# A recommendation tower on one core: tables selected with one fp32 matmul a cell, a tenth table for units 3 to 7, 64 gathered rows in the ring

## What was changed

The tables are loaded straight into one fp32 buffer, `table`, and the 0/1 matrices are fp32 too; each cell is multiplied once, in fp32. The steps that made the upper and lower parts are gone, and with them the staging buffers in `eT` and `gram`. A tenth table (table 6) is loaded later and is selected for units 3 to 7 in place of being gathered, so 616 cells are multiplied in place of 576, and tiles 6 to 15 gather 16 rows each in place of 17. The ring of gathered rows has 64 slots in place of 40, with five sets of landing semaphores in place of three, and the ring of 0/1 matrices four parts in place of three. Two early lots are placed one table later, and the first load of dense features follows the tables.

```diff
-CHOICE = [25, 24, 23, 22, 20, 18, 13, 12, 7]
-PER_UNIT = [9] * 8
+CHOICE = [25, 24, 23, 22, 20, 18, 13, 12, 7, 6]
+PER_UNIT = [9, 9, 9, 10, 10, 10, 10, 10]
...
-ROWS_RING = 40
+ROWS_RING = 64
+
+TILES_AHEAD = 5
 ET_RING = 4
 IDS_RING = 4
-PARTS_RING = 3
+PARTS_RING = 4
...
-        table_hi = sb("table_hi", [P, NS, CELLS, P], F32R)
-        table_lo = sb("table_lo", [P, NS, CELLS, P], F32R)
+        table = sb("table", [P, NS, CELLS, P])
         rows = sb("rows", [P, ROWS_RING, P])
-        onehot = sb("onehot", [P, PARTS_RING, PART, UNIT], F32R)
+        onehot = sb("onehot", [P, PARTS_RING, PART, UNIT])
...
-        raws = [flat[:, k * CELLS * P:(k + 1) * CELLS * P] for flat, count in (
-                    (eT[:, 2:4, :, :, :].rearrange("p t q i f -> p (t q i f)"), 6),
-                    (gram[:, :, :, :, :].rearrange("p b i g q -> p (b i g q)"), 3)) for k in range(count)]
-        RAWS = len(raws)
...
-        landed = [[sem(f"landed{i}_{n}") for n in range(NL)] for i in range(3)]
+        landed = [[sem(f"landed{i}_{n}") for n in range(NL)] for i in range(TILES_AHEAD)]
...
             def load_table(k):
-                if k >= RAWS:
-                    sp.wait_ge(table_hi_ready, k - RAWS + 1)
-                    sp.wait_ge(table_lo_ready, k - RAWS + 1)
-                raw = raws[k % RAWS]
-                flat = tables[CHOICE[k]].rearrange("(p c) d -> p (c d)", p=CP)
-                sp.dma_start(raw[0:112, :], flat[0:112, :]).then_inc(raw_in[k], 16)
-                sp.dma_start(raw[112:CP, :], flat[112:CP, :]).then_inc(raw_in[k], 16)
+                flat = tables[CHOICE[k]].rearrange("(p c) d -> p c d", p=CP)
+                sp.dma_start(table[0:112, k, :, :], flat[0:112, :, :]).then_inc(table_in[k], 16)
+                sp.dma_start(table[112:CP, k, :, :], flat[112:CP, :, :]).then_inc(table_in[k], 16)
...
-            load_x(0)
-            for k in range(3, NS):
+            for k in range(3, PER_UNIT[0]):
                 load_table(k)
                 if k + 1 < PER_UNIT[0]:
                     load_spread(0, k + 1)
+            load_x(0)
             load_x(1)
...
+            for k in range(PER_UNIT[0], NS):
+                load_table(k)
...
-            def lower_part(k):
-                dve.wait_ge(table_hi_ready, k + 1)
-                nc.vector.tensor_tensor(table_lo[0:CP, k, :, :].rearrange("p c d -> p (c d)"),
-                                        raws[k % RAWS][0:CP, :],
-                                        table_hi[0:CP, k, :, :].rearrange("p c d -> p (c d)").bitcast(F32),
-                                        ALU.subtract).then_inc(table_lo_ready, 1)
...
-            for k in range(NS):
-                lower_part(k)
-                if k < PER_UNIT[0]:
-                    make_part(0, 2 * k)
-                    make_part(0, 2 * k + 1)
+            for h in range(TABLE_PARTS * PER_UNIT[0]):
+                make_part(0, h)
             for h in range(PARTS_RING):
...
-            def upper_part(k):
-                act.wait_ge(raw_in[k], 32)
-                nc.scalar.copy(table_hi[0:CP, k, :, :].rearrange("p c d -> p (c d)"), raws[k % RAWS][0:CP, :])\
-                  .then_inc(table_hi_ready, 1)
...
-            upper_part(0)
-            upper_part(1)
             for k in range(PER_UNIT[0]):
-                if k + 2 < NS:
-                    upper_part(k + 2)
                 copy_chosen(0, k)
                 if k in EARLY_LOTS:
                     copy_lot(0, EARLY_LOTS[k])
...
                     if c == 0:
                         if k >= max(PER_UNIT[:u], default=0):
-                            pe.wait_ge(table_hi_ready, k + 1)
-                            pe.wait_ge(table_lo_ready, k + 1)
+                            pe.wait_ge(table_in[k], 32)
                         if i >= 2:
                             pe.wait_ge(chosen_out, i - 1)
                     if q % PART == 0:
                         pe.wait_ge(parts_made, at + 1)
                     hot = onehot[0:CP, at % PARTS_RING, q % PART, :]
-                    nc.tensor.matmul(chosen_ps[i % 2][:, 0:UNIT], table_hi[0:CP, k, c, :], hot,
-                                     start=(c == 0), stop=False)
-                    last = nc.tensor.matmul(chosen_ps[i % 2][:, 0:UNIT], table_lo[0:CP, k, c, :], hot,
-                                            start=False, stop=(c == CELLS - 1))
+                    last = nc.tensor.matmul(chosen_ps[i % 2][:, 0:UNIT], table[0:CP, k, c, :], hot,
+                                            start=(c == 0), stop=(c == CELLS - 1))
                     if q % PART == PART - 1:
                         last.then_inc(parts_used, 1)
...
-EARLY_LOTS = {1: 0, 3: 1, 4: 2, 6: 3, 7: 4}
+EARLY_LOTS = {1: 0, 3: 1, 5: 2, 7: 3, 8: 4}
```

More of the change, by code:

```diff
@@ L9 @@
 F32 = mybir.dt.float32
-F32R = mybir.dt.float32r
 I32 = mybir.dt.int32
@@ L208, in dlrm_tower @@
         spread_in = [sem(f"spread_in{i}") for i in range(IDS_RING)]
-        raw_in = [sem(f"raw_in{k}") for k in range(NS)]
+        table_in = [sem(f"table_in{k}") for k in range(NS)]
         x_in = [sem(f"x_in{i}") for i in range(X_RING)]
@@ L215, in dlrm_tower @@
         row_of_ready = sem("row_of_ready")
-        table_hi_ready = sem("table_hi_ready")
-        table_lo_ready = sem("table_lo_ready")
         w1d_ready = sem("w1d_ready")
-        landed = [[sem(f"landed{i}_{n}") for n in range(NL)] for i in range(3)]
+        landed = [[sem(f"landed{i}_{n}") for n in range(NL)] for i in range(TILES_AHEAD)]
         lots_turned = sem("lots_turned")
@@ L368, in _ @@
                                 ap=ids[:, T, TABLE_OF[f]:TABLE_OF[f] + 1], axis=0),
-                        ).then_inc(landed[T % 3][n], 16)
+                        ).then_inc(landed[T % TILES_AHEAD][n], 16)
         @block.vector
@@ L491, in copy_products @@
                 at = T * BATCHES + m
-                if T == 0 and m == 0:
-                    act.wait_ge(table_lo_ready, NS)
                 if m < 2 and T >= 2:
@@ L551, in transpose_lot @@
                 L, lot = FIRST_LOT[T] + n, lots(T)[n]
-                pe.wait_ge(landed[T % 3][n], 16 * sum(len(lots(t)[n]) for t in range(T % 3, T + 1, 3) if n < len(lots(t))))
+                pe.wait_ge(landed[T % TILES_AHEAD][n], 16 * sum(len(lots(t)[n]) for t in range(T % TILES_AHEAD, T + 1, TILES_AHEAD) if n < len(lots(t))))
                 if L >= 2:
```

## The computation

```python
e = jnp.stack([tbl_0[ids[:, 0]], ..., tbl_25[ids[:, 25]]], axis=1)
sd = jnp.einsum('bfd,bd->bf', e, dense)            # 26 products with the dense features
ss = jnp.einsum('bfd,bgd->bfg', e, e)              # 325 products between rows
iu, ju = jnp.triu_indices(26, k=1)
z = jnp.concatenate([dense, sd, ss[:, iu, ju]], axis=1)
h = jnp.concatenate([z, dense], axis=1)
h = jnp.maximum(h @ W_top1 + b_top1, 0.0)          # 607 -> 512
h = jnp.maximum(h @ W_top2 + b_top2, 0.0)          # 512 -> 256
y = h @ W_top3                                     # 256 -> 1
```

## Baseline

| | before |
|---|---|
| time, median of 3 runs | 377.62 us (377.48 to 379.87) |
| the profiled execution's own time | 380.66 us |
| its span in the trace | 378.9 us |
| TensorE matmuls, weight loads busy | 90%, 87% of the span |
| GpSimd, VectorE, ScalarE busy | 69%, 59%, 40% |
| mean granted TensorE clock | 0.977 of full speed |
| chain that ended last, by engine | PE 57%, POOL 15%, DMA 11% |
| first record of a selection matmul, of a product matmul | 10.99 us, 45.13 us |
| selection matmuls (L543 and L545), records | 576 and 576 |

### Profiler output for the unedited kernel

The page is one execution under the profiler, slowest core; times in us unless marked ns, Lnnn a source line. Parts: engine busy times, 40 slices in busy tenths (PEclk is TensorE's granted clock), DMA queues, the critical chain, the costliest instruction groups (busy, mean ns, idle before and its releaser), DMA issues.

```text
span 378.9 us, 10475 instructions
## 1 busy us (share of the span) xinstructions
PE 339.5 (90%) x4312; PEld 327.8 (87%) x4312; DVE 223.9 (59%) x705; ACT 152.3 (40%) x228; POOL 261.5 (69%) x279
## 2 busy tenths in 40 slices
PE   2776798899999999999999999999999989978856
PEld 1665698899999999999999999999998989967856
DVE  1999867455765756664756575576556476531312
ACT  2355465325353544445452625353434424331100
POOL 5777777777777777777777777777777777774000
PEclk9999999899999999999999999999999999996988
DMA  7999786455535654465545454565454542524110
GB/s 181 223 233 226 186 204 130 112 104 107 119 99 111 135 103 118 102 122 116 117 100 118 107 126 93 112 129 109 107 107 110 106 118 55 112 59 91 27 34 1
DMA packets 75924, 44.22 MB, mean 117 GB/s; under 512 B 53298, under 2 KB 69794, under 8 KB 75878
## 3 DMA queue, kind: packets, MB, share of 16 engines
q1 hardware_dynamic: 67174, 25.72, 32.3%
q0 software_dynamic: 8704, 17.84, 19.7%
HBM read 37.78 MB, written 5.76 MB: 115 GB/s over the span
## 4 chain that ended last, share of the span: by engine, by line
PE 57%; POOL 15%; DMA 11%; issue 6%; SPq 5%; DVE 3%; ACT 2%; POOLq 0%; ACTq 0%
POOL rows L365 15%; PE chosen_ps L543 11%; PE chosen_ps L545 11%; PE product L574 10%; PE layer_ps L596 9%; PE turned L556 7%; PE layer_ps L602 6%; PE layer_ps L591 3%; DMA gram<-in_tbl 3%; DMA rows<-in_tbl,ids 3%; DMA eT<-in_tbl 3%; SPq L283 2%; DMA gram_dram<-gram 2%; DVE onehot L386 2%; DMA pairs<-gram_dram 2%
## 5 line engine op out<-in xcount | busy, mean ns | idle before, releaser
L365 POOL DMA_INDIRECT rows<-in_tbl,ids x272 | 260.7, 958 | 84.5 <-issue 76.8
L386 DVE TENSOR_SCALAR onehot<-ids_spread,row_of 128x256 fp32r<-128x256 int32 x576 | 179.1, 378 | 15.3 <-PE chosen_ps L545 14.0
L543 PE MATMUL chosen_ps<-onehot,table_hi 125*128 125x256 f32 x576 | 153.0, 301 | 15.9 <-DVE onehot L386 15.9
L545 PE MATMUL chosen_ps<-onehot,table_lo 125*128 125x256 f32 x576 | 143.8, 285 | 0.0
L543 PEld LDWEIGHTS chosen_ps<-onehot,table_hi 125*128 125x128 f32 x576 | 110.9, 193 | 19.6 <-issue 9.9
L545 PEld LDWEIGHTS chosen_ps<-onehot,table_lo 125*128 125x128 f32 x576 | 111.2, 193 | 0.0
L468 ACT COPY eT<-turned 128x512 f32<-128x512 f32 (+1 forms) x80 | 51.4, 643 | 76.4 <-PE turned L556 74.7
L497 ACT COPY gram<-product 118x416 f32<-118x416 f32 x58 | 50.2, 913 | 60.5 <-PE product L574 58.1
L415 DVE TENSOR_SCALAR h1T<-layer_ps,b 128x128 f32<-128x128 f32 x64 | 22.5, 351 | 86.5 <-PE layer_ps L596 83.7
L478 ACT COPY eT<-chosen_ps 128x256 f32<-128x256 f32 x72 | 46.0, 638 | 43.9 <-PE chosen_ps L545 43.6
L596 PE MATMUL layer_ps<-pairs,w1p 117*128 117x128 f32 x384 | 57.2, 288 | 5.8 <-DMA pairs<-gram_dram 5.8
(11 more groups left out here) (20 smaller groups left out, 49.5 us busy)
## 6 DMA issues: line engine op xcount, KB each, us to landing
ids_spread<-in_ids_rows SPq DMA_DIRECT2D x72, 128.0 KB
gram_dram<-gram SPq DMA_DIRECT2D x64, 87.8 KB
rows<-in_tbl,ids POOLq DMA_INDIRECT x272, 3.3
eT<-in_tbl SPq DMA_DIRECT2D x6, 448.0 KB
pairs<-gram_dram SPq DMA_DIRECT2D x32, 58.5 KB
gram<-in_tbl SPq DMA_DIRECT2D x3, 448.0 KB
xT<-in_xT SPq DMA_DIRECT2D x8, 128.0 KB, 6.2
pairs<-gram_dram SPq DMA_DIRECT2D x16, 45.5 KB
```

The lines of the kernel that those rows point to most:

```text
L365: nc.gpsimd.indirect_dma_start(out=rows[:, at % ROWS_RING, :], out_offset=None, in_=tables[TABLE_OF[f]], in_offset=bass.IndirectOffsetOnAx ...
L386: made = nc.vector.tensor_scalar(onehot[:, at % PARTS_RING, j, :], ids_spread[:, i % IDS_RING, :], row_of[:, c:c + 1], None, ALU.is_equal)
L543: nc.tensor.matmul(chosen_ps[i % 2][:, 0:UNIT], table_hi[0:CP, k, c, :], hot, start=(c == 0), stop=False)
L545: last = nc.tensor.matmul(chosen_ps[i % 2][:, 0:UNIT], table_lo[0:CP, k, c, :], hot, start=False, stop=(c == CELLS - 1))
```

## On the chip

New time over old: 1.265, so slower.

The changed kernel takes 479.06 us (median of 4 runs, 478.33 to 479.28), the kernel before 378.62 us beside it: 1.265 times as long, 95% interval 1.261 to 1.269. The profiled execution took 478.33 us, its span is 476.5 us; before it was 380.66 and 378.9, so the two traces differ by 97.6 us where the medians differ by 100.4: the traced execution of the kernel before is 2 us longer than the median of its runs.

What follows compares the result with a forecast made beforehand. The prediction took TensorE to bound the kernel from about 60 us to 340 us. 377.6 us before, plus 117 for cells, plus 1 for the start, minus 7 for hidden waits, gave about 488 us, between 477 and 498.

Steps and rivals of the forecast that it cites:

- The price of a cell: On TensorE, one fp32 matmul of 256 columns was to cost 0.44 us, against 0.24 us for two fp32r matmuls.
- The price of a unit: On TensorE, units 1 and 2 were to cost 14.4 us more each, units 3 to 7 17.6 us each; together 117 us.
- The rival: If weight loading set the layers' 0.222 us, cells cost at most about 0.24 us, end about 368 us; faster by over 1%: 0.02.
- The start: Up to the first products, dropped upper and lower part steps against dearer cells of unit 0: 0 to +2 us.
- The waits that longer units hide: Waits for gathers and for the pairs' way through DRAM, hidden by longer units: -4 to -9 us in all.
- The larger ring brings little: The larger ring and fewer gathers relieve GpSimd, which has a third of its time to spare, so bring little else.

## Afterwards

### Why the prediction was right

The prediction was 488 us for the kernel with one fp32 matmul a cell, within 477 to 498; it took 479.06 us, 100 us more than before. The mechanism and the main price were right. The range held, but only by 2 us: all the misses went the same way.

The main cause is the price of the matmul. With fp32 a cell of 256 columns takes TensorE 0.432 us, where two fp32r matmuls took 0.24, and TensorE was already busy 49.5 of 50 us in mid-kernel. Two fp32r matmuls put back, with ScalarE's rounding before them and all else of the change kept (but the lower part of the tables left out), took 372.9 us: the form of the matmul is worth 106 us. The fp32 pass alone, without the tenth table and the larger rings, took 461.4 us, 83 us above the kernel before. The tenth table, with the larger rings, adds the other 17.7 us: its 40 cells, less the transposes saved, come to 16.2 us on the engine that bounds the kernel, and what they relieve is GpSimd, for which TensorE hardly waits any more. One pass in place of two is fewer instructions, but not less time: the Trainium skill, "FP8 and Floating Point Precision", section TensorE Precision Notes, says that a true fp32 matmul makes four passes through the array. The traces agree roughly: 0.432 us against 0.12 for one fp32r matmul of the same columns is 3.6 times.

- **The price of a cell, 0.44 us in proportion to the columns of the fp32 layers.** Right, and slightly high: 0.432. The price of a unit came out as 13.84 us more for unit 2 (14.4 said), where TensorE hardly waited before. The rival, that the layers' 0.222 us was the loading of weights and 256 columns would cost no more than 0.24 us, is refuted by the same numbers: 128 and 256 columns cost 1.74 and 1.69 ns a column. It put the end at 368 us; with cells at 0.24 us the kernel took 372.9. Over units 1 to 7 this term was 112.9 us (2 x 13.8 + 5 x 17.06) for 117 said.
- **The start, 0 to +2 us.** Right, +0.1 us, and for the reason given: with two fp32r passes and no lower part the first product came at 39.66 us, with the fp32 pass at 45.25, so what the dropped steps gave back (5.5 us against the kernel before) the fp32 cells took.
- **The waits that longer units hide, -4 to -9 us.** The mechanism was right and the size too small: between the two traces the term measured about -15.5 us (4.4 + 3.5 + 7.7 by stretches, rounded). Between the medians, which lie 100.4 us apart, the same sum leaves it about -12.6, an estimate. The step that was mis-sized is this one. Its largest piece is the very end, of which the stretch that the prediction read (300 to 340 us) holds only the beginning: from tile 14 on the kernel before waited 3.71 us for rows and then ran at a granted clock of 0.50 from 342.6 to 347 us, and the stretch fell from 46.5 to 38.8 us. Leaving out 32 of the 272 gathers in the kernel before, with TensorE's work unchanged, brought that stretch to 39.2 us and tiles 10 to 13 from 84.98 to 81.70 us. The 4.4 us in the first two tiles were not tried by a run. The trace shows a wait of 2.40 us there for pairs on their way through DRAM, then records at the lower clock, and neither in the changed kernel. With those 32 gathers left out, which alters nothing before tile 8, the same two tiles began 1.8 us later and took 2.0 us less, so 2 us of the 4.4 were not tied to the kernel's work. The last wait for pairs was not hidden: 3.42 us before, 3.08 after.
- **The larger ring brings little.** Right: with 40 slots put back the changed kernel took 478.73 us.

The misses add up: 8.5 us of waits and 3.9 us of cells, with 0.9 us at the start, make the 13 us by which the sum of the prediction (+111 us) exceeds the difference of the two traces (+97.6 us).

### What to carry to other kernels

Price a matmul by the step between the starts of neighbouring records of the same type, scaled by columns, and not by the number of instructions: two fp32r matmuls that add up a rounded value and its remainder were cheaper than one in fp32 (0.24 against 0.43 us at 256 columns). When work is moved from one engine to another, ask which of them will bound the kernel after the rest of the change: the tenth table and the ring were remedies for late gathers, and the fp32 pass had removed that problem by making TensorE later still (with both left out, the fp32 kernel still never waited for rows). The idle time of the engine that bounds a kernel is worth reading stretch by stretch, up to the very end: a wait of 3.71 us there cost nearly twice that (the stretch was 7.3 us shorter without it), because a granted clock of 0.50 came after it.

### What the runs showed of the hardware that was not expected

A wait does not always cost the clock. In the kernel before, TensorE waited 2.40 us for the first pairs, and the stretch from 65 to 75 us shows granted clocks of 0.89 and 0.77 (TensorE's timeline, then two windows; the granted clock is the third number from the end):

```profile
67.47 0.94 PE L596 MATMUL layer_ps<-pairs,w1p 117*128 117x128 f32 x6 [2.40 <-DMA pairs<-gram_dram]
```

```profile
65.00:70.00 5.00, 2.60 (x52) 2.41 (x53) 1.48 (x6) 0.82 (x2) 3.86 (x4) 0.89 0.50 129
70.00:75.00 5.00, 5.00 (x55) 4.91 (x52) 2.14 (x9) 2.52 (x4) 3.78 (x4) 0.77 0.42 100
```

In the kernel before with 32 of its 272 gathers left out, the same wait was 2.16 us, and the stretch of the first two tiles shows 1.00:

```profile
46.97:84.39 37.42, 34.72 (x487) 33.74 (x487) 22.66 (x74) 18.16 (x28) 28.43 (x30) 1.00 0.68 147
```

That stretch took 39.40 us in the one, from 45.13 us on, and 37.42 us in the other, from 46.97 us on, so the two kernels were level again after it. The runs of the kernel before spread over 3.7 us (376.45 to 380.17), the shortest at a mean granted clock of 0.990 and the longest at 0.973; whether this wait makes the spread is not shown.
